# The fill of a cross-attention loop in another order: rows first, own keys last

**Trace summary.** One profiled execution on the slowest core, in us unless ns is written; L12 is line 12 of the kernel. 1 busy time (PEld: TensorE's weight loads), 2 busy tenths in 40 slices (PEclk: granted clock), 3 DMA queues, 4 the chain that ended last, 5 costly groups with the idle time before them and its releaser, 6 DMA issues.

```text
span 376.1 us, 8910 instructions
## 1 busy us (share of the span) xinstructions
PE 362.6 (96%) x2772; PEld 314.7 (84%) x2772; DVE 275.6 (73%) x798; ACT 291.0 (77%) x553; POOL 223.2 (59%) x183
## 2 busy tenths in 40 slices
PE   7769999999999999999999999999999999998996
PEld 6457888888888888888888888888888788998995
DVE  5999988988988888888889889889864334335532
ACT  1549888889888888888888888888887735784784
POOL 2577757567566566566566576676664140676374
PEclk9989999999999999999999999999999999999999
DMA  8445454333444333554110111110000000000000
GB/s 271 157 127 181 156 155 134 108 100 123 153 154 130 91 114 125 153 153 130 44 40 23 42 29 34 42 31 13 0 2 3 0 3 0 2 0 2 3 0 14
DMA packets 21322, 28.61 MB, mean 76 GB/s; under 512 B 1443, under 2 KB 16692, under 8 KB 21300
## 3 DMA queue, kind: packets, MB, share of 16 engines
q1 hardware_dynamic: 20432, 27.73, 23.8%
q10 hardware_dynamic: 868, 0.61, 0.5%
HBM read 28.20 MB, written 0.13 MB: 75 GB/s over the span
## 4 chain that ended last, share of the span: by engine, by line
PE 90%; DVE 3%; ACT 3%; DMA 2%; issue 1%; SPq 0%; POOL 0%; ACTq 0%; DVEq 0%
PE bank L859 15%; PE s_banks L876 14%; PE bank L838 13%; PE bank L895 9%; PE bank L899 6%; PE bank L897 6%; PE bank L900 6%; PE bank L896 6%; PE bank L1016 6%; PE s_banks L1005 4%; PE bank L1005 3%; DMA x_in<-in_ctx 2%; ACT e_f L564 1%; ACT e_hi L569 1%; DVE x_stats L611 1%
## 5 line engine op out<-in xcount | busy, mean ns | idle before, releaser
L665 DVE TENSOR_TENSOR e_lo<-e_f,e_hi 128x512 fp32r<-128x512 f32 x98 | 85.3, 906 | 42.3 <-ACT e_hi L489 30.6
L384 POOL TENSOR_TENSOR k_rs<-k_ms,minus_half 128x8 f32<-128x8 f32 x49 | 90.8, 1854 | 23.1 <-DVE k_ms L659 23.1
L378 POOL TENSOR_TENSOR x_rstd<-x_var,minus_half 128x2 f32<-128x2 f32 x49 | 34.4, 703 | 71.7 <-DVE x_var L622 71.5
L489 ACT ACTIVATE e_hi<-e_f 128x512 fp32r<-128x512 f32 x98 | 61.5, 629 | 5.6 <-PE bank L900 1.0
L482 ACT ACTIVATE e_f<-s_banks,bias 128x512 f32<-128x512 f32 x98 | 62.7, 704 | 1.9 <-PE s_banks L876 1.9
L876 PE MATMUL s_banks<-q,kT 64*128 64x128 f32 x784 | 57.9, 288 | 0.0
L391 POOL TENSOR_TENSOR kn<-k_sb,k_rs 128x512 f32<-128x512 f32 x49 | 53.6, 1094 | 6.5
L876 PEld LDWEIGHTS s_banks<-q,kT 64*128 64x128 f32 x784 | 48.4, 190 | 8.8 <-issue 8.6
L859 PE MATMUL bank<-wk_hi,xT 128*128 128x256 f32 x196 | 51.4, 284 | 1.6 <-ACT k_sb L468 0.9
L859 PE MATMUL bank<-wk_lo,xT 128*128 128x256 f32 x196 | 50.9, 281 | 0.0
L895 PE MATMUL bank<-e_hi,x_hl 128*128 128x512 f32 x98 | 47.6, 485 | 0.0
(11 more groups left out here) (169 smaller groups left out, 759.1 us busy)
## 6 DMA issues: line engine op xcount, KB each, us to landing
x_in<-in_ctx SPq DMA_DIRECT2D x49, 192.0 KB, 2.4
w<-in_L_attn_W SPq DMA_DIRECT2D x8, 1024.0 KB, 6.4
w<-in_L_ffn_W SPq DMA_DIRECT2D x8, 1024.0 KB, 6.2
w<-in_wkvT SPq DMA_DIRECT2D x1, 512.0 KB, 4.6
w<-in_wlkvT SPq DMA_DIRECT2D x1, 512.0 KB, 5.7
w<-in_wqT ACTq DMA_DIRECT2D x1, 256.0 KB, 4.8
woT<-in_woT ACTq DMA_DIRECT2D x1, 256.0 KB, 6.2
x_nat<-in_x SPq DMA_DIRECT2D x1, 128.0 KB, 2.4
```

What stands on the lines that cost most here:

```text
L384: gp.tensor_tensor(k_rs[:], k_ms[:], minus_half[:, 0:2 * H], ALU.pow).then_inc(k_rs_ready, 1)
L489: act.activation(e_hi[:, j], e_f32[:, j], ACT.Copy).then_inc(e_hi_ready, 1)
L665: dve.tensor_tensor(e_lo[:, j], e_f32[:, j], e_hi[:, j].bitcast(F32), ALU.subtract).then_inc(e_split, 1)
```

**Starting point.**

- median of 3 runs: 378.93 us (377.93 to 380.07)
- the profiled execution: 378.03 us, span 376.1 us
- busy: PE / DVE / ACT / POOL: 362.6 / 275.6 / 291.0 / 223.2 us
- chain that ended last: PE 90%, DVE 3%, ACT 3%, DMA 2%, issue 1%
- from issue to landing: x_nat (first in its queue): 2.4 us, 128 KB
- wkvT, wlkvT (second and third in it): 4.6 us, 5.7 us, 512 KB each
- rows (x_in), median of all / of those issued before 20 us: 2.4 us / 6.2 us, 192 KB

**Reference program.**

```python
ln = layernorm(layernorm(x)) * ln_l_g + ln_l_b      # latents, 128 x 256 (outer norm has no gain)
xn = layernorm(ctx_768) * ln_x_g + ln_x_b           # context, 12544 x 192
q = ln @ Wq.T
k, v = split(concat([xn @ Wkv.T, ln @ Wlkv.T]))     # context keys, then 128 "own" keys
qn, kn = rmsnorm(q) * SCALE, rmsnorm(k)             # per head: 4 heads of 64
out = softmax(mask(qn @ kn.T)) @ v                  # the mask is on context rows only
x = x + out @ Wo.T + bo
x = x + top1_experts(layernorm(x))                  # 8 experts, 256 -> 512 -> 256
x = x + top2_experts(layernorm(x))
```

**Change tried.** The load of rows 0 is put ahead of the context weight, which is loaded in two halves, keys and values; rows 1 go ahead of the latent weight. TensorE takes the gain off the key half first, turns rows 0 and makes keys 0 before the query. The query is normed and turned alone; the own keys follow later, are turned just before the loop into a tile of their own, and their scores and exponentials move to the end of the loop. Short turns (`stay_warm`) are put into the fill at two places. The parts on VectorE and TensorE, cut, with the new helpers:

```diff
@@ sync (loads)
-            sp.dma_start(wkvT[:], ...).then_inc(w_loaded["wkvT"], 16)
-            sp.dma_start(wlkvT[:], ...).then_inc(w_loaded["wlkvT"], 16)
...
-            for i in range(RING):
+            load(0, 0)
+            for name, part in (("wkT", slice(0, DL)), ("wvT", slice(DL, 2 * DL))):
+                sp.dma_start(wkvT[:, :, part], t["wkvT"].rearrange("c p n -> p c n")[:, :, part]).then_inc(w_loaded[name], 16)
+            load(1, 1)
+            sp.dma_start(wlkvT[:], ...).then_inc(w_loaded["wlkvT"], 16)
+            for i in range(2, RING):
                 load(i, i)
@@ gpsimd
             rows_rstd(0, 0)
+            power(2, 0, 1)
+            rows_rstd(1, 1)
+            keys_rstd(0, 0)
+            power(3, 0, H)
+            keys_normed(0, 0)
             gp.wait_ge(amax_ready, 1)
...
@@ scalar
             high_rows(0, 0)
-            act.wait_ge(qkv_in_psum, 1)
-            act.activation(qk[:, 0], bank[1][:, 0:DL], ACT.Copy).then_inc(qk_ready, 1)
...
             keys_copied(0, 0)
+            act.wait_ge(qkv_in_psum, 1)
+            act.activation(qk_sq[:, 0], bank[1][:, 0:DL], ACT.Square).then_inc(qk_squared, 1)
+            act.activation(qk[:, 0], bank[1][:, 0:DL], ACT.Copy).then_inc(qk_ready, 1)
...
+            keys_T(1, 1)
+            act.wait_ge(own_kT_in_psum, 1)
+            act.activation(own_kT.rearrange("p c n -> p (c n)"), bank[7][:, 0:2 * P], ACT.Copy).then_inc(own_kT_ready, 1)
+            run_steps(act, step, 3, LOOP_FIRST, LOOP_END, LAST, KEEP)
+
             act.wait_ge(own_scores, 1)
             for a in range(2):
                 act.activation(e_own[:, a * 2 * P:(a + 1) * 2 * P], OWN_BANK[a][:, 0:2 * P], ACT.Exp,
                                bias=shift[:, 1:2]).then_inc(own_probs, 1)
...
-            run_steps(act, step, 3, LOOP_FIRST, LOOP_END, LAST, KEEP)
@@ vector
-            link(normalise(1, lat[0][:], x_nat[:]))
-            variance(lat[0][:])
...
             rows_stats(0, 0)
             rows_variance(0, 0)
+            link(normalise(1, lat[0][:], x_nat[:]))
...
+            rows_normed(0, 0)
+            variance(lat[0][:])
+            dve.wait_ge(taken_off_in_psum, 1)
...
+            last.then_inc(wk_ready, 1)
+            low_rows(0, 0)
+            normalise(2, lat[1][:], lat[0][:]).then_inc(lat_ready, 1)
+            dve.wait_ge(wk_hi_ready, 1)
+            dve.tensor_tensor(wk_lo[:], wk[:], wk_hi[:].bitcast(F32), ALU.subtract).then_inc(prep_done, 1)
+            low_rows_T(0, 0)
+            rows_stats(1, 1)
             dve.wait_ge(latT_in_psum, 1)
...
+            dve.wait_ge(qk_squared, 1)
+            mean_square(0)
+            rows_normed(1, 1)
...
+            low_rows(1, 1)
             dve.wait_ge(rstd_ready, 3)
+            dve.wait_ge(qk_ready, 1)
+            heads_normed(0).then_inc(q_normed, 1)
+            rows_stats(2, 2)
             low_rows_T(1, 1)
+            dve.wait_ge(q_in_psum, 1)
             dve.tensor_scalar(q[:].rearrange("p c n -> p (c n)"), ...).then_inc(q_ready, 1)
+            rows_variance(2, 2)
+            keys_summed(1, 1)
+            keys_mean(1, 1)
             rows_normed(2, 2)
             rows_stats(3, 3)
             rows_variance(3, 3)
             low_rows(2, 2)
+            dve.wait_ge(qk_squared, 2)
+            mean_square(1)
...
+            dve.wait_ge(rstd_ready, 4)
+            dve.wait_ge(qk_ready, 2)
+            heads_normed(1).then_inc(own_k_normed, 1)
             rows_stats(5, 5)
             rows_normed(4, 4)
@@ tensor
                 scores(s - 2, r - 2)
+                if r - 2 == NP - 1:
+                    pe.wait_ge(own_kT_ready, 1)
+                    head_scores(OWN_BANK, own_kT).then_inc(own_scores, 1)
...
+            def stay_warm(n):
+                for _ in range(n):
+                    turn(bank[6][:, 0:P], ident[:])
...
+            pe.wait_ge(last_gain_ready, 1)
+            pe.wait_ge(w_loaded["wkT"], 16)
+            taken_off(bank[5][:, 0:DL], bank[6][:, 0:DL], slice(0, DL)).then_inc(taken_off_in_psum, 1)
+            pe.wait_ge(w_loaded["wvT"], 16)
+            taken_off(bank[7][:, 0:DL], bank[7][:, DL:2 * DL], slice(DL, 2 * DL)).then_inc(taken_off_v_in_psum, 1)
+            rows_T(0, 0)
             pe.wait_ge(lat_ready, 1)
...
+            pe.wait_ge(prep_done, 1)
+            keys(0, 0)
             pe.wait_ge(latT_ready, 1)
...
             rows_T(1, 1)
+            stay_warm(4)
             keys(1, 1)
-            pe.wait_ge(qk_normed, 1)
+            pe.wait_ge(q_normed, 1)
...
             keys_T(0, 0)
-            rows_T(2, 2)
+            stay_warm(6)
             pe.wait_ge(q_ready, 1)
-            pe.wait_ge(own_kT_ready, 1)
+            pe.wait_ge(amax_ready, 1)
             scores(0, 0)
-            head_scores(OWN_BANK, own_kT).then_inc(own_scores, 1)
+            rows_T(2, 2)
             keys(2, 2)
             rows_T(3, 3)
             keys_T(1, 1)
+            pe.wait_ge(own_k_normed, 1)
+            for c in range(2):
+                last = turn(bank[7][:, c * P:(c + 1) * P], qk[:, 1, c * P:(c + 1) * P])
+            last.then_inc(own_kT_in_psum, 1)
             run_steps(pe, step, 3, LOOP_FIRST, LOOP_END, LAST, KEEP)
```

More of the change, by code:

```diff
@@ L164, in perceiver_block @@
         q = sb("q", [P, 2, P])
-        own_kT = prep(2, P)
+        own_kT_sb = sb("own_kT", [P, 2, P])
+        own_kT = own_kT_sb[:]
         e_own = sb("e_own", [P, 512])
@@ L215, in perceiver_block @@
         XT_BANK, K_BANK, KT_BANK = bank[2], bank[3], bank[4]
-        OWN_BANK = [bank[7], bank[0]]
+        OWN_BANK = [bank[7], KT_BANK]
         def place(h):
@@ L225, in perceiver_block @@
         x_nat_loaded = sem("x_nat_loaded")
-        w_loaded = {n: sem(f"{n}_loaded") for n in ("wqT", "wkvT", "wlkvT", "woT")}
+        w_loaded = {n: sem(f"{n}_loaded") for n in ("wqT", "wkT", "wvT", "wlkvT", "woT")}
         cols_loaded = sem("cols_loaded")
@@ L230, in perceiver_block @@
         taken_off_in_psum = sem("taken_off_in_psum")
+        taken_off_v_in_psum = sem("taken_off_v_in_psum")
         dve_step = sem("dve_step")
@@ L243, in perceiver_block @@
         v_own_ready = sem("v_own_ready")
-        qk_normed = sem("qk_normed")
-        qkT_in_psum = sem("qkT_in_psum")
+        q_normed = sem("q_normed")
+        own_k_normed = sem("own_k_normed")
+        q_in_psum = sem("q_in_psum")
         gain_ready = sem("gain_ready")
@@ L250, in perceiver_block @@
         q_ready = sem("q_ready")
+        own_kT_in_psum = sem("own_kT_in_psum")
         own_kT_ready = sem("own_kT_ready")
@@ L318, in _ @@
             sp.dma_start(x_nat[:], t["x"][0]).then_inc(x_nat_loaded, 16)
-            sp.dma_start(wkvT[:], t["wkvT"].rearrange("c p n -> p c n")).then_inc(w_loaded["wkvT"], 16)
-            sp.dma_start(wlkvT[:], t["wlkvT"].rearrange("(c p) n -> p c n", p=P)).then_inc(w_loaded["wlkvT"], 16)
             def load(i, r):
@@ L326, in load @@
                              if not isinstance(i, int) else ctx_rows[i]).then_inc(x_loaded[r % RING], 16)
-            for i in range(RING):
+            load(0, 0)
+            for name, part in (("wkT", slice(0, DL)), ("wvT", slice(DL, 2 * DL))):
+                sp.dma_start(wkvT[:, :, part], t["wkvT"].rearrange("c p n -> p c n")[:, :, part]).then_inc(w_loaded[name], 16)
+            load(1, 1)
+            sp.dma_start(wlkvT[:], t["wlkvT"].rearrange("(c p) n -> p c n", p=P)).then_inc(w_loaded["wlkvT"], 16)
+            for i in range(2, RING):
                 load(i, i)
@@ L335, in _ @@
                 if dst is w2[1]:
-                    sp.wait_ge(own_probs, 2)
+                    sp.wait_ge(own_kT_ready, 1)
                 with sp.Fori(0, 4 // QUARTERS) as turn:
@@ L364, in _, with power @@
                     allow_small_or_imprecise_dtypes=True).then_inc(consts_ready, 1)
-            def power(n, cols):
+            def power(n, first, end):
                 gp.wait_ge(var_ready, n)
-                gp.tensor_tensor(pow_out[:, 0:cols], pow_in[:, 0:cols], minus_half[:, 0:cols], ALU.pow).then_inc(rstd_ready, 1)
+                gp.tensor_tensor(pow_out[:, first:end], pow_in[:, first:end], minus_half[:, first:end], ALU.pow).then_inc(rstd_ready, 1)
             gp.wait_ge(consts_ready, 5)
-            power(1, 1)
-            power(2, 1)
+            power(1, 0, 1)
             def rows_rstd(i, r):
@@ L405, in _ @@
             gp.tensor_scalar(shift[:, 1:2], shift[:, 0:1], 0.0, None, ALU.min).then_inc(pool_step, 1)
-            rows_rstd(1, 1)
             gp.wait_ge(small_loaded, 16 * SMALL)
@@ L410, in _ @@
             gp.tensor_tensor(bias[:], mask_f[:], shift[:, 1:2].broadcast_to([P, NT]), ALU.add).then_inc(bias_ready, 1)
-            power(3, 2 * H)
             rows_rstd(2, 2)
-            keys_rstd(0, 0)
-            keys_normed(0, 0)
-            rows_rstd(3, 3)
             keys_rstd(1, 1)
             keys_normed(1, 1)
+            rows_rstd(3, 3)
+            power(4, H, 2 * H)
             rows_rstd(4, 4)
@@ L428, in _ @@
```

(127 more changed lines are left out.)

**Predicted.** TensorE was taken to bound the loop after the fill, so a shorter fill carries to the end. The terms -4 + 2 + 0.55 gave about -1.5 us, the clock 0.4 us more: 377.0 us, range 374.8 to 379.4.

**Effect.** New time over old: 1.007, so slower.

| | before | after |
|---|---|---|
| median of 15 runs | 378.06 us | 380.88 us (380.05 to 382.50) |
| ratio to before | 1 | 1.007 (95%: 1.0058 to 1.0081) |
| the profiled execution | 378.03 us, span 376.1 us | 380.88 us, span 379.1 us |

The change makes the kernel slower by 0.7%; 2 us less had been forecast, counted from the 378.93 us of the first three runs. The profiled spans differ by 3.0 us. The timeline of after answers to the earlier trace rows and, where the loop starts, to the earlier trace rows: rows 0 are reached 3.26 us sooner and their keys 2.96 us sooner, yet the loop starts 0.94 us later, at 32.09 us.

What follows compares the result with a forecast made beforehand.

Steps and rivals of the forecast that it cites:

- A gain of 2.4 us: Fill ahead of the loop: 4 us sooner, less 2 us given back, plus 0.4 us from the clock.
- What holds the fill is the data of rows 0, and then VectorE's order: Fill: loading rows 0 earlier brings the first key product from 15.09 to near 11 us, 4 us sooner.
- 4 forecast: Fill: first key product 4 us sooner, near 11 us, by summing VectorE's instructions.
- I give back 2 us: Fill: VectorE's reordered work costs 2 us of the 4; loop's first key product from 31.15 to about 29 us.
- Own scores, 0.55 us at the loop's end: Loop's end: own scores add 0.55 us on TensorE; their exponentials should hide behind the last value products.
- The clock may come back earlier: Fill, 25 to 31.15 us: added turns may restore the clock, 0.78 before, sooner; counted as 0.4 us more gain.
- The rival for a slower time: Whole kernel: VectorE's order returns all 4 us, waits cost 1, own scores 0.55; 380.5 us; chance of slower 0.12.
- 1 us of added waits: Slower rival's term: the waits added by the change cost 1 us; no more exact place given.

Runs made afterwards that it cites:

- the first three experiments: Changed kernel, three constant writes behind VectorE's loop: 380.02 us; kernel before, one constant write split into four: 379.72 us; changed kernel, query turned before keys 1: 380.04 us.

**Why the prediction was wrong.**

The prediction was 377.0 us, faster by 2 us; measured were 380.88 us, slower by 2.8 us. In the traces the changed kernel is 3.0 us longer: 1.04 us by the first steps of the loop, 1.50 us in one step in its middle and 0.45 us for the own scores at its end.

The main cause of the slowdown, half of it in the trace, and one that the prediction did not have, is that the change makes the part ahead of VectorE's loop three instructions longer. With that place of the loop, VectorE stands still at each return of the loop, for 2.78 and 2.75 us at the two returns and for 2.27 us once more behind the first, without any engine that it waits for, while the packets of the instruction queue double from 11 to 22. TensorE, which bounds the loop, loses 1.50 us to it in the trace, all of it at the first return: VectorE has the slack for a stand of 2.75 us, but not for a second one in the same step. With three constant writes moved behind the loop and nothing else, the idle times and the packets went and the ratio to the kernel before fell from 1.007 to 1.0045; with one constant write of the kernel before split into four and nothing else, they came, and that kernel took 1.06 us more, though in its trace the loop lost only 0.52 us and the rest of the difference arose in the fill, at a lower granted clock.

Against the forecast the larger miss is the fill, all that stands ahead of the loop. A gain of 2.4 us had been forecast there, 2 us from the order and 0.4 us from the clock; it became a loss of 1.04 us, 3.4 us off, where the loop's return is 1.5 us off. The steps below say why.

The Trainium skill has this on the page "Runtime: NRT & Kernel Launch", section "Instruction fetch mechanics": a taken branch whose target is no longer in the engine's small window of instructions has to fetch it before anything runs. By that rule the trace agrees in kind: around each return the instruction queue has four packets in the three kernels that stand still and none in the four that do not. The page gives no price, and here VectorE stood 2.75 to 2.9 us at each return. That a fetch is what it waits for is inferred from these packets; which boundary the three instructions crossed, no run here shows. The second stand, 1.3 to 2.3 us, is not at the branch. It stands only where a weight load of 1024 KB runs at the return and the third packet comes some 6 us behind the first instead of some 3.5 us; that the load delays the fetch was not tried.

Step by step:

- "What holds the fill is the data of rows 0, and then VectorE's order": the first half is the step that failed. The first key product did come 2.96 us sooner (4 forecast), but VectorE was held by the data for 0.83 us only, as the row of its first instruction on rows 0 already said in the kernel before. Until then it did work on the latents that has to be done in any case, and the change moved this behind rows 0. From 3.3 us to the loop's first key product VectorE was busy 24.38 of 27.85 us before, so all its idle time there was 3.5 us; after the change it was busy 24.61 of 28.79 us, idle for 4.2 us. With the loads alone put in the new order and every engine's list as before, the kernel was 0.8 us faster: that is the idle time which the data had cost.
- "I give back 2 us", of the 4 us, to VectorE's order was 3.9 us: from 2.96 us sooner at the first key product to 0.94 us later at the start of the loop, not 2 us sooner. That is 0.7 us more of VectorE's idle time and 0.2 us more of its work. VectorE now waited 1.3 us for the query's turns, which TensorE had behind ten key products; with the turns put ahead of them the ratio fell from 1.007 to 1.0047. The work of 0.2 us more is read from the trace alone and was not tried.
- Own scores, 0.55 us at the loop's end: 0.45 us, and their exponentials did hide. This was right.
- "The clock may come back earlier", 0.4 us: it did not. Between 25 and 31.15 us the granted clock was 0.72 after and 0.78 before; TensorE had been idle for 2.13 us ahead of 26.04 us; in the kernel before its longest wait between 5 and 32 us was 1.3 us.
- The rival for a slower time, 380.5 us, came close to the measured 380.88 us, in part by luck. It had the give-back right, 4 us where 3.9 were measured, and the own scores; but its 1 us of added waits stands where the trace has the 1.50 us at the loop's return, which neither forecast had.

With both mended, place and turns, the kernel took 378.83 us, ratio 1.0016 (0.9997 to 1.0035): no difference that can be measured. The order itself neither wins nor loses much: in the trace of that kernel the loop runs 0.4 us ahead of the kernel before, and the own scores eat it with 0.45 us. The earlier load alone, in the old order, had won 0.8 us.

**What to carry to other kernels.**

An earlier start is worth only the idle time of the engine that does the work: before counting a head start, sum that engine's idle time over the stretch, and take what the rows say ended it. As here, an edit that changes the number of instructions ahead of a long unrolled loop can change what the loop's return costs, so after such an edit look at the returns for waits of kind "issue" and at the instruction packets, and where they grew move a few instructions across the loop before judging the edit. Start times of the same product, piece by piece, side by side, show in one table whether time is lost once or in every step.

**What was not expected of the hardware.**

- The price of a return of VectorE's loop, with 216 instructions in the body, counted without those that only handle semaphores, jumped from nothing visible to 2.75 to 2.9 us by three more instructions ahead of it. One instruction at 124.76 us, deep in the first step, was held for another 2.27 us. TensorE paid only for the two together: it lost 1.50 us at the first return and nothing at the second.
- VectorE's norm of the query (128x256) took 1.26 us beside a multiplication on GpSimd that began 0.06 us before it, and the same instruction for the own keys took 0.42 us without one. The timeline of after:

```profile
17.79 1.04 POOL L397 TENSOR_TENSOR kn<-k_sb,k_rs 128x512 f32<-128x512 f32 x1
17.85 1.26 DVE L743 TENSOR_TENSOR w<-w,pow_out 128x256 f32<-128x256 f32 x1 [0.20 <-POOL pow_out L376]
...
29.53 0.42 DVE L743 TENSOR_TENSOR w<-w,pow_out 128x256 f32<-128x256 f32 x1
```

  The Trainium skill, page "SBUF — State Buffer", section "SBUF: two separate sides", says that an operation of VectorE with two inputs in SBUF and one of GpSimd that reads SBUF exclude each other for a whole instruction. The trace agrees: 0.84 us more is close to the 0.98 us that GpSimd's instruction still had to run. It is no cost of the change alone: in the kernel before, too, an operation of VectorE took 1.13 us beside such a multiplication, at 27.07 us.
- The mean granted clock differs from one execution of the same kernel to the next, and the traces place the difference in the fill: between 42.82 and 290 us it is 1.00 before and after. In the session of the first three experiments the kernel before had a median span of 375.1 us in the 5 runs with a mean granted clock of 1.0, 375.95 us in the 16 with 0.995 and 376.7 us in the 5 with 0.991. A single profile of a fill is therefore compared with another only beside its clock.
